# Far sums added by VectorE in heads 0 to 6, and a new order for the last head and the first feed-forward stages

**Profiler page.** How to read it: one execution, slowest core, us unless ns; L and a number is a source line. 1 busy time by engine, 2 the same in 40 slices (tenths; PEclk the granted TensorE clock), 3 DMA queues, 4 the chain that set the end, 5 groups by cost and what they waited for, 6 DMA issues and landing times.

```text
span 1113.3 us, 22978 instructions; the slowest of 8 cores (1099.2 to 1113.3 us)
## 1 busy us (share of the span) xinstructions
PE 1007.9 (91%) x6464; PEld 537.4 (48%) x6464; DVE 786.2 (71%) x1769; ACT 728.7 (65%) x1204; POOL 353.7 (32%) x275
## 2 busy tenths in 40 slices
PE   1869999999899999999985899939999999999997
PEld 1434646566565655656552444414444444444443
DVE  5863487767768676776866744886969696969673
ACT  3867767667667676767677641427777777777870
POOL 3334273553537445463653287000000000000000
PEclk9999999999999999999996899978999999999999
DMA  7772665868879598753739365423434343534231
GB/s 218 224 209 85 126 132 81 185 113 148 158 118 166 105 164 145 139 113 60 177 129 148 111 210 212 160 82 95 149 117 152 114 155 111 158 108 163 66 114 76
DMA packets 127623, 153.06 MB, mean 137 GB/s; under 512 B 76280, under 2 KB 108152, under 8 KB 125568
## 3 DMA queue, kind: packets, MB, share of 16 engines
q1 hardware_dynamic: 120512, 119.40, 43.5%
q0 software_dynamic: 6080, 31.46, 11.6%
q10 hardware_dynamic: 912, 0.73, 0.2%
HBM read 107.27 MB, written 59.41 MB: 150 GB/s over the span
## 4 chain that ended last, share of the span: by engine, by line
PE 66%; DVE 11%; issue 10%; DMA 5%; ACT 5%; POOL 1%; DVEq 1%; ACTq 0%; SPq 0%; POOLq 0%
PE PS L764 54%; DMA a_xt<-x 2%; PE PS L782 1%; PE PS L799 1%; PE PS L790 1%; PE PS L841 1%; PE PS L844 1%; PE PS L808 1%; DMA a_xv<-x 1%; PE PS L852 1%; PE PS L745 1%; DVE s_rz L1234 1%; POOL elu L615 1%; DVE fqT L1189 1%; PE PS L827 1%
## 5 line engine op out<-in xcount | busy, mean ns | idle before, releaser
L764 PE MATMUL PS<-xnT,wq 128*128 128x512 bf16 x1536 | 393.3, 386 | 1.3 <-ACT vT L938 1.0
L1082 ACT ACTIVATE tmp<-vF,s_cw 128x512 bf16<-128x512 bf16 x320 | 203.0, 716 | 36.9 <-DVE xnT L1327 36.9
L764 PEld LDWEIGHTS PS<-xnT,wq 128*128 128x128 bf16 x1536 | 139.2, 99 | 116.3 <-issue 13.5
L1327 DVE TENSOR_TENSOR xnT<-xnT,tmp 128x2048 bf16<-128x2048 bf16 x98 | 119.6, 1221 | 43.8 <-ACT tmp L1082 35.2
L679 POOL DMA_DIRECT2D y<-b_x x32 | 17.6, 549 | 403.7 <-DVE b_x L1351 403.7
L615 POOL TENSOR_SCALAR elu<-qT 128x1040 bf16<-128x1040 bf16 x32 | 92.6, 2904 | 135.3 <-DVE fqT L1193 133.6
L764 PE MATMUL PS<-xk,wk 128*128 128x512 bf16 x512 | 121.6, 394 | 4.0 <-DVE xk L1291 4.0
L764 PE MATMUL PS<-wv,ka 128*128 128x512 bf16 x512 | 117.7, 384 | 5.8 <-DVE b_r L1340 5.3
L764 PE MATMUL PS<-wr,xs 128*128 128x512 bf16 x512 | 116.2, 380 | 0.0
L764 PE MATMUL PS<-wo,xnT 128*128 128x512 bf16 x448 | 102.5, 386 | 12.5 <-DVE xnT L1327 12.5
L603 POOL COPY qP<-qT 128x512 bf16<-128x512 bf16 x64 | 74.6, 1175 | 90.4 <-ACT qT L938 90.4
(11 more groups left out here) (105 smaller groups left out, 1647.8 us busy)
## 6 DMA issues: line engine op xcount, KB each, us to landing
b_x<-x SPq DMA_DIRECT2D x32, 512.0 KB, 4.5
y<-b_x POOLq DMA_DIRECT2D x32, 512.0 KB, 3.7
vW<-v_sp SPq DMA_DIRECT2D x8, 1044.1 KB, 10.9
vt_sp<-vT SPq DMA_DIRECT2D x64, 130.0 KB, 4.0
vF<-vt_sp SPq DMA_DIRECT2D x16, 520.0 KB, 3.7
v_sp<-vP SPq DMA_DIRECT2D x8, 1032.0 KB, 6.8
xs<-xnT SPq DMA_DIRECT2D x8, 1024.0 KB, 7.1
xnT<-ht_sp SPq DMA_DIRECT2D x7, 1024.0 KB, 5.7
```

What stands on the lines that cost most here:

```text
L764: last = e.matmul(bank(dbank(n)), lhs, rhs, start=(kc == 0), stop=(kc == 7), skip_group_check=True)
L1082: last = e.activation(tmp[:, k % 2, h % 4, :], vF[:, h, 2 + j:514 + j], AF.Copy, scale=s_cw[:, h, j:j + 1])
L1327: e.tensor_tensor(acc, acc, tmp[:, k % 2, :, :], ALU.add).then_inc(SM["dv_ca"], 1)
```

**Old kernel.**

| | before |
|---|---|
| median of 3 runs | 1112.2 us (1111.58 to 1115.97) |
| profiled execution, its own time | 1114.87 us |
| its span, slowest of 8 cores | 1113.3 us (others from 1099.2) |
| TensorE (PE) busy | 1007.9 us, 91% |
| VectorE (DVE) busy | 786.2 us, 71% |
| ScalarE (ACT) busy | 728.7 us, 65% |
| GpSimd (POOL) busy | 353.7 us, 32% |
| granted TensorE clock, mean | 0.961 of full speed |

**Reference program.**

```python
q, k, v = split(xn @ Wqkv)                        # per head 4096 x 128
offsets = [0, 1, 2, 4, ..., 4096]                 # each position sees itself and powers of two back
w    = softmax(q . k[pos - offsets] / sqrt(128))  # invalid positions masked
tele = sum(w * v[pos - offsets])
conv = causal depthwise convolution of v, 7 taps
low  = fq @ (fk^T v) / (fq . sum(fk) + 1e-6)      # fq, fk = elu(q) + 1, elu(k) + 1
attn = xn + (tele + conv + low) @ Wo
xr, xk = mu_r * xn + (1 - mu_r) * prev(xn), mu_k * xn + (1 - mu_k) * prev(xn)
ffn  = sigmoid(xr @ Wr^T) * (relu(xk @ Wk^T)^2 @ Wv^T)
```

**Modification.** It does two things. In heads 0 to 6 the near values go into an empty PSUM bank; VectorE then adds `fW` to the bank, into a new f32 buffer `nu` in SBUF, and takes reciprocal and products from there. The bank and `fW` are given free after that addition (`dv_nu`). Head 7 keeps the identity product. The second part is a new order from the last pass on. The last pass holds half a dense tile in every second slot (FK of stage 0 and the two first FR tiles), and the eight FK tiles of stage 1 go into feed-forward stage 0, which now has 40 places, with all eight CV tiles behind them. The mixes of stage 1 go with them, those of stage 2 go from stages 0 and 1 to later places in stage 1. The diagonal matrices have a place of their own in the space of `wo`, so that `wo` is loaded after the last CV tile and the state load `load_hF(1)` no longer waits for CV. VectorE makes 4 of the 14 taps of stage 1 and not 6, and the taps are spread otherwise.

```diff
     if h == H - 1:
-        if 22 <= s < 38:
-            return ("FK", 0, (s - 22) // 2)
-        if 40 <= s < 44:
-            return ("FR", 0, (s - 40) // 2)
-        return ("FK", 1, (s - 46) // 2) if s >= 46 else None
-    return (("V", "K", "Q")[s // 16], h + 1, s % 16 // 2)
+        k = (s - 22) // 2
+        if s < 22 or s % 2 or k >= 20:
+            return None
+        return ("FK", 0, k // 2) if k < 16 else ("FR", 0, (k - 16) // 2), k % 2
+    return (("V", "K", "Q")[s // 16], h + 1, s % 16 // 2), s % 2
...
-FFO0 = FFO[0:8] + tuple(("CV", h) for h in range(4)) + FFO[8:12] + tuple(("CV", h) for h in range(4, 8)) + FFO[14:18] + tuple(
+FFO0 = FFO[0:8] + tuple(("K", b) for b in range(8)) + tuple(("CV", h) for h in range(8)) + FFO[8:12] + FFO[14:18] + tuple(
     t for t in FFO if t[0] == "W")
+
+
+def nffn(st):
+    return len(FFO0) if st == 0 else len(FFO)
...
-        return ("FK", st + 1, t[1]) if 0 < st < NST - 1 else None
+        return ("FK", st + 1, t[1]) if st < NST - 1 else None
...
-    return 18 + 3 * i // 2 if st == 1 else 12 + 2 * i
+    return 16 + 7 * i // 4 if st == 1 else 12 + 2 * i
...
-    for ss, t in ((st, f + 32), (st + 1, f)):
+    for ss, t in ((st, f + 32), (st + 1, f + 32 - nffn(st))):
...
-        return "AVAVAVA"[j]
+        return "AAVAAVA"[j]
...
+    nu, _ = at("nu", [128, 387], F32, o)
...
+    s_dg, _ = at("s_dg", [128, 56, 128], BF16, o + 16384 - 56 * 256)
...
+        return s_dg[:, 55 - (7 * h + j), :]
...
+        if u[0] == "NW" and u[1] < H - 1:
+            return "dv_nu", n * u[1] + u[2] + 1
...
-                e.wait_ge(SM["pe_w"], WN[("NW", h - 1, NCH - 1)] + 1)
+                e.wait_ge(SM["dv_nu"], NCH * h)
...
-            if st == 1:
-                e.wait_ge(SM["pe_d"], DN[("CV", H - 1, 0)] + 1)
...
-        e.wait_ge(SM["pe_a"], AN[("HT", H - 1, NCH - 1)] + 1)
-        e.wait_ge(SM["d_htb"], 16 * H)
+        load_hF(1)
+        load_vF(1, 0)
+        load_vF(1, 1)
+        e.wait_ge(SM["pe_d"], DN[("CV", H - 1, 0)] + 1)
         e.wait_ge(SM["d_woc"], 16)
         e.dma_start(out=wo[:], in_=wo_sp).then_inc(SM["d_wo"], 16)
-        load_vF(1, 0)
-        load_vF(1, 1)
-        load_hF(1)
...
-        e.wait_ge(SM["dv_xr"], 2)
         for h in range(H):
+            if h == 1:
+                e.wait_ge(SM["pe_a"], AN[("HT", H - 1, NCH - 1)] + 1)
+                e.wait_ge(SM["d_htb"], 16 * H)
...
-            e.matmul(bank(b, 0, 129 * n), s_id[:], fW[:, 3 * c:3 * c + n, :].rearrange("p j c -> p (j c)"),
-                     start=True, stop=False, skip_group_check=True)
+            if h == H - 1:
+                if c in (0, 5):
+                    e.wait_ge(SM["d_fwa" if c == 0 else "d_fwb"], 16 * H)
+                e.matmul(bank(b, 0, 129 * n), s_id[:], fW[:, 3 * c:3 * c + n, :].rearrange("p j c -> p (j c)"),
+                         start=True, stop=False, skip_group_check=True)
             for i in range(n):
                 last = e.matmul(bank(b, 129 * i, 129 * i + 129), eb[:, e_near(h, c) % EB, 128 * i:128 * i + 128], vW[:, 3 * c + i, :],
-                                start=False, stop=True, skip_group_check=True)
+                                start=(h < H - 1), stop=True, skip_group_check=True)
...
-                if h == H - 1 and s in (38, 40):
-                    mix_products(1, (s - 38) // 2, "k")
-                if h == H - 1 and s in (42, 44):
-                    mix_products(1, (s - 42) // 2, "r")
...
+                if st == 0 and f in (2, 3):
+                    mix_products(1, f - 2, "k")
+                if st == 0 and f in (9, 11):
+                    mix_products(1, (f - 9) // 2, "r")
...
+            if h < H - 1:
+                if c in (0, 5):
+                    e.wait_ge(SM["d_fwa" if c == 0 else "d_fwb"], 16 * (h + 1))
+                if h + c > 0:
+                    e.wait_ge(SM["dv_h"], NCH * h + c)
+                sums = nu[0:p, 0:129 * m].rearrange("p (j d) -> p j d", j=m)
+                e.tensor_tensor(sums, src, fW[0:p, 3 * c:3 * c + m, :], ALU.add).then_inc(SM["dv_nu"], 1)
+                src = sums
+                e.wait_ge(SM["dv_nu"], NCH * h + c + 1)
...
-                    if s in (16, 34):
-                        mix_d(s // 34)
+                    if s in (16, 58):
+                        mix_d(s // 58)
                     if s in (18, 20):
                         mix_k(0, (s - 18) // 2)
                     if s in (22, 24):
                         mix_r(0, (s - 22) // 2)
-                    if s in (39, 41):
-                        mix_k(1, (s - 39) // 2)
-                    if s in (43, 45):
-                        mix_r(1, (s - 43) // 2)
...
-                if st + 2 < NST:
+                if st == 0:
+                    if f in (4, 6):
+                        mix_k(1, (f - 4) // 2)
+                    if f in (11, 13):
+                        mix_r(1, (f - 11) // 2)
+                if st == 1:
+                    if f == 2:
+                        mix_d(2)
+                    if f in (7, 9):
+                        mix_k(2, (f - 7) // 2)
+                    if f in (12, 14):
+                        mix_r(2, (f - 12) // 2)
+                if 0 < st < NST - 2:
                     if f == 22:
                         mix_d(st + 2)
-                    if st > 0 and f in (26, 29):
+                    if f in (26, 29):
                         mix_k(st + 2, (f - 26) // 3)
-                if st == 1 and f in (0, 2):
-                    mix_k(2, f // 2)
-                if 2 <= st + 1 < NST and f in ((4, 6) if st == 1 else (1, 4)):
-                    mix_r(st + 1, f // 4 if st > 1 else f // 6)
+                if 1 < st < NST - 1 and f in (1, 4):
+                    mix_r(st + 1, f // 4)
```

More of the change, by code:

```diff
@@ L121, in dense_at @@
         n = s // 2 if h < 0 else 4 + s // 2
-        return ("VKQ"[n // 8], 1, n % 8) if n < 24 else None
+        return (("VKQ"[n // 8], 1, n % 8), s % 2) if n < 24 else None
     if h == H - 1:
-        if 22 <= s < 38:
-            return ("FK", 0, (s - 22) // 2)
-        if 40 <= s < 44:
-            return ("FR", 0, (s - 40) // 2)
-        return ("FK", 1, (s - 46) // 2) if s >= 46 else None
-    return (("V", "K", "Q")[s // 16], h + 1, s % 16 // 2)
+        k = (s - 22) // 2
[3 more added lines that the diff above has]
+    return (("V", "K", "Q")[s // 16], h + 1, s % 16 // 2), s % 2
 P0 = (("V", 0), ("K", 0), ("Q", 0))
@@ L188, in dense_order @@
     for h in range(-1, H):
-        out += [dense_at(h, s) for s in range(0, nslots(h), 2) if dense_at(h, s) is not None]
+        out += [dense_at(h, s)[0] for s in range(nslots(h)) if dense_at(h, s) is not None and dense_at(h, s)[1] == 0]
     n0 = len(out)
     for st in range(NST):
-        out += [ffn_at(st, f) for f in range(32) if ffn_at(st, f) is not None]
+        out += [ffn_at(st, f) for f in range(nffn(st)) if ffn_at(st, f) is not None]
     return {d: n for n, d in enumerate(out)}, n0
@@ L363, in build_nc @@
              "ac_d", "ac_x", "ac_ln", "ac_tv", "ac_tf", "ac_ef", "ac_en", "ac_ke", "ac_qe", "ac_ht", "ac_fo", "ac_mk", "ac_mr", "ac_k", "ac_ka", "ac_r", "ac_cp",
-             "dv_c", "dv_st", "dv_ln", "dv_nb", "dv_mf", "dv_mn", "dv_kv", "dv_kvb", "dv_fk", "dv_fq", "dv_fo", "dv_lo", "dv_h",
+             "dv_c", "dv_st", "dv_ln", "dv_nb", "dv_mf", "dv_mn", "dv_kv", "dv_kvb", "dv_fk", "dv_fq", "dv_fo", "dv_lo", "dv_h", "dv_nu",
              "dv_nm", "dv_md", "dv_xk", "dv_xr", "dv_ca", "dv_cv", "dv_v", "dv_y1", "dv_w",
@@ L673, in pool_prog @@
         for st in range(NST):
-            for f in range(32):
+            for f in range(nffn(st)):
                 d = ffn_at(st, f)
@@ L836, in near_values @@
                 e.wait_ge(SM["d_vwb"], 16 * (h + 1))
-                e.wait_ge(SM["d_fwa"], 16 * (h + 1))
-            if c == 5:
-                e.wait_ge(SM["d_fwb"], 16 * (h + 1))
             n = nwin(c)
-            e.matmul(bank(b, 0, 129 * n), s_id[:], fW[:, 3 * c:3 * c + n, :].rearrange("p j c -> p (j c)"),
-                     start=True, stop=False, skip_group_check=True)
+            if h == H - 1:
[3 more added lines that the diff above has]
+                         start=True, stop=False, skip_group_check=True)
             for i in range(n):
                 last = e.matmul(bank(b, 129 * i, 129 * i + 129), eb[:, e_near(h, c) % EB, 128 * i:128 * i + 128], vW[:, 3 * c + i, :],
-                                start=False, stop=True, skip_group_check=True)
+                                start=(h < H - 1), stop=True, skip_group_check=True)
             last.then_inc(SM["pe_w"], 1)
@@ L866, in tensor_prog @@
                 if d is not None:
-                    dense(d, s % 2)
+                    dense(*d)
                 if kv_at(h, s) is not None:
@@ L1100, in scalar_prog @@
             for s in range(nslots(h)):
-                d = dense_at(h, s)
-                if d is not None and s % 2 == 1:
+                d, half = dense_at(h, s) or (None, 0)
```

(9 more changed lines are left out.)

**After the run.**

| | before | after |
|---|---|---|
| median | 1113.7 us (1111.6 to 1116.0, 4 runs) | 1135.3 us (1135.0 to 1136.6, 4 runs) |
| profiled span, slowest core | 1113.3 us | 1133.8 us |
| TensorE busy | 1007.9 us | 1003.6 us |
| VectorE busy | 786.2 us | 833.0 us |

A forecast was written before the change was run, and what follows sets the result against it. The prediction took TensorE to bound the kernel, waiting only in the last pass and at the seam of the first two feed-forward stages. Its sum was 1112.2 - 20 - 4 + 4 = 1092 us, range 1076 to 1111.

The forecast's parts named there:

- 4 us lost: Last pass: eight FK tiles (14.5 us) leave it and run exposed later; it shrinks by less than they cost, 4 us lost.
- 91 identity products are 15 us: Head passes: 91 identity matmuls go from TensorE, 0.17 us each at the dense rate, 15 us in all.
- I give 11 of the 15 us back: Head passes: VectorE's additions, 7.3 us a head plus semaphores, make it the limit at times; 4 us gained remain.
- strongest other side: VectorE limits every near phase, 3.5 us a head, costing 25 us; last pass 8 us worse; 1125 us; slower had chance 0.10.
- I expect 20 us back: Seam of first two feed-forward stages: idle plus slow matmuls are 22.4 us; lighter VectorE queue and reordering return 20 us.
- The order's two terms: The new order's forecast effects: 20 us gained at the feed-forward seam and 4 us lost in the last pass.

**Why the prediction was wrong.**

The prediction said 1092 us, from 20 us gained at the seam of the first feed-forward stages, 4 us gained in the head passes and 4 us lost in the last pass. The time was 1135.3 us.

The main cause is the addition by VectorE in chunks 0 to 3 of the 13 chunks of near values of each head, heads 0 to 6. With only those 28 additions the kernel took 1.0214 times the time before, as with all 91 (1.0197); with those 28 given back to TensorE it took 0.9965, the same as with the new order and no addition (0.9962). In slots 31 to 38 VectorE's queue holds near sums, masks and the last three of the four fk activations of the next head (fk = elu(k) + 1), and at slot 38 TensorE needs all four of these. Three additions stand ahead of the last one, and each pushes it back by 0.56 us and a semaphore wait of 0.17 us. TensorE's wait for them in passes 0 to 5 rose from 5.4 to 20.3 us. The chunks behind slot 38 come where TensorE does not wait for VectorE's last result: in one pass of the kernel after VectorE was busy 17.6 of 20 us from 292 to 312 us and TensorE 13.3 of 20; from 312 to 340 us VectorE was busy 21.3 of 28 us and TensorE all but 0.05 us. The 63 additions there, net of the identity products that they replace, cost nothing measurable.

That the loss sits in those four chunks is shown by two runs; that it passes through the wait for fk is read from the traces. From the first to the last transpose of the next heads' values, which spans the same slots in both kernels, the time grew by 23.3 us. TensorE's idle time in it rose from 19.9 to 40.3 us, 14.9 us of that ahead of the fk transposes and 4.4 us for near masks. Its busy time rose from 416.3 to 419.2 us, although 78 identity products were gone, at a mean granted clock of 0.96 and not 0.98. No run moved the fk activations ahead of the additions, which would have tested the wait alone, and none took the clock's part by itself.

The steps of the prediction, one by one:

- "91 identity products are 15 us": the columns were counted rightly, but this is TensorE's work and not the kernel's time. With the far sums left out and nothing in their place, the kernel gained about 3 us over the new order alone, and the two intervals overlap. It was read from 54.01 busy us of 56 that TensorE bounds the passes. With less to do it did not get through them sooner (435.9 us from the first to the last transpose of values, against 436.2 before the change): its busy time there fell from 416.3 to 406.2 us and its idle time rose from 19.9 to 29.7 us, and the wait ahead of the fk transposes was 12.0 us and not 5.4.
- "I give 11 of the 15 us back": this is the term that failed most, 4 us gained in the head passes. It was drawn from VectorE's mean share, 42 us of 56 going to 50. The sum itself was a little high: a pass takes some 67 us, so that 7.3 us a pass are 6.1 us in 56. The share did stay below that, 42.9 of 56 us between those transposes (39.3 before), and still the loss was 29.6 us for the addition alone (ratio 1.0265). An average over a pass of 48 slots says nothing of 8 slots in which VectorE is nearly full and TensorE needs its last result. The prediction named waits for VectorE, 3.5 us a head in every near phase, as its strongest other side (1125 us), and gave slower a chance of only 0.10.
- Two costs were not in the sum. The products now read `nu` from SBUF, and those that met a copy of GpSimd waited for it; with the sum written back into PSUM the kernel took 1127.1 and not 1135.3 us, so this is about 8 us. And TensorE ran slower behind the longer gaps, as the busy times above show. So slower matmuls used up what the missing products had saved.
- "I expect 20 us back" at the seam of the first two feed-forward stages: the stalls of 5.31 and 12.48 us went, but one of 0.74 us stayed in the output product of stage 1 and one of 6.92 us came in that of stage 2, behind its first four matmuls. VectorE's queue now holds mixes, taps and gates together there (it was busy 16.35 of 20 us). The 12 matmuls behind the gap took 4.57 us, 1.9 us more than at the dense rate. From the last output product of stage 0 to the end the profiled execution went from 403.4 us (1113.3 - 709.9) to 391.3 us (1133.8 - 742.5): 12.1 us gained. The direction was right, the size was not.
- "4 us lost" in the last pass: the pass shrank by as much as the eight FK tiles cost (14.5 us). With the new order alone the first value tile started at 645.2 us, before at 660.0, although it had waited 5.1 us for its weights; what was lost came behind it. Up to the first output product it took 59.4 us (704.6 - 645.2) in place of 36.3 us (696.3 - 660.0), 23.1 us more. Of these 14.5 us are the tiles and 5.3 us TensorE's wait for the diagonal matrices from GpSimd, which is read from the trace; no run took it away. The remaining 3.3 us are in TensorE's busy time, 53.9 us at a mean granted clock of 0.95 where 36.0 + 14.5 us were due. The net is 8.3 us lost and not 4.

So the new order was worth 4 us and not 16, and the addition cost 24 to 30 us where a gain of 4 was forecast. The order's two terms had the right signs, the addition's had the wrong one.

**What to carry to other kernels.**

Before work is moved onto an engine with a low average share, look for the stretch in which another engine waits for its last result, and count what would stand in the queue ahead of it: here 28 of 91 moved operations made the whole loss, and the other 63 cost nothing net. A busy share of 96% does not show that an engine sets the pace; leave the work out and time it, which here was worth about 3 us and not 15. A stall that is taken out of one seam of stages can return at the next one: here 17.1 of 17.8 us of stalls went, and 6.9 us came one stage later.

**What the runs showed of the hardware.**

VectorE's product with its f32 operand in PSUM and its bf16 operand in SBUF never took more than 355 ns in the kernel before. With both operands in SBUF it took up to 1929 ns. The rows are of the products before and after (count: min, median, max in ns; first and last start):

```profile
L1265 DVE SCALAR_TENSOR_TENSOR t<-PS,s_rd,t x296: 339/343/355, 158.8 to 654.4; 112x128 bf16<-112x128 f32 x144, 64x128 bf16<-64x128 f32 x4
```

```profile
L1274 DVE SCALAR_TENSOR_TENSOR t<-nu,s_rd,t x259: 337/347/1929, 159.3 to 612.6; 112x128 bf16<-112x128 f32 x126, 64x128 bf16<-64x128 f32 x4
```

A slow one falls together with two copies of GpSimd: they ran from 302.12 to 304.16 us, and three products that began at 302.39 us took 2.45 us in place of 0.88. The Trainium skill, page "SBUF — State Buffer", section "SBUF: two separate sides", describes a pair of SBUF ports that a VectorE operation with two SBUF inputs and a GpSimd operation that reads SBUF take exclusively, each for its whole length, so that the other one waits. For the copies the trace agrees, by those times. For another operation of GpSimd it does not: a `tensor_scalar` (128x1024 bf16) is recorded from 298.86 to 301.62 us, and three products that began inside it, at 300.32 us, took their usual 0.88 us. With the sum written into PSUM (561 ns, against 555 ns into SBUF) the products stayed at 345 ns, and part of the wait was met by the masks instead (485 ns against 350).
